# Temporal sums kept in PSUM and multiplied in rounded parts, in an attention and exponential-memory kernel

## The chip, the cores and the metric

The kernel runs on one core of a Trainium2 chip. The metric is the device time of one execution in microseconds (us). The engines named below are PE (TensorE, matrix products), DVE (VectorE), ACT (ScalarE), POOL (GpSimd) and SP (SyncE, which only issues DMAs here). PE, ACT and DVE reach PSUM, where products land; POOL works in SBUF alone in this kernel.

## The reference

32 sequences of 256 positions and 256 channels go through an attention block with residual, and then through a recurrent block with residual:

```
def _L0_cond_ref(query, key, value, braak_embed, braak_stages):
    bias = braak_embed[braak_stages][..., None]
    q = query + bias
    attn = jnp.einsum('bsd,btd->bst', q, key)
    attn = jax.nn.softmax(attn, axis=-1)
    return jnp.einsum('bst,btd->bsd', attn, value)
...
    ctx = causal_ema(x, tau_ctx)
    gate_in = jnp.concatenate([x, ctx], axis=-1)
    wg = jax.nn.sigmoid(jnp.einsum('btc,ec->bte', gate_in, Wg) + bg)
    gated = x * wg
    h1 = jax.nn.gelu(jnp.einsum('btc,hc->bth', x, Wn1) + bn1, approximate=False)
    mod = 0.5 + jax.nn.sigmoid(jnp.einsum('bth,dh->btd', h1, Wn2) + bn2)
    traces = jax.vmap(lambda tau, m: causal_ema(gated * m[..., None], tau))(tau_raws, jnp.moveaxis(mod, -1, 0))
    blend_w = jax.nn.softmax(blend, axis=0)
    temporal = jnp.einsum('dbtc,dc->btc', traces, blend_w)
    gate = jax.nn.sigmoid(jnp.einsum('btc,ec->bte', temporal, Wtemp) + btemp)
    soma = jax.nn.gelu(jnp.einsum('btc,ec->bte', x, Wsoma) + bsoma, approximate=False)
    out = jnp.einsum('btc,ec->bte', soma * gate, Wout)
...
x = x + _L0_cond_ref(x, fside, fside, braak_embed, itok)
x = x + _L1_cond_ref(x, ...)
```

`causal_ema` is the recurrence h = alpha h + b over positions. There are 32 of them (one for each tau), blended channel by channel into `temporal`.

## The kernel before

The 32 sequences are taken in 16 pairs; a tile such as `x2T` or `acc` holds 2 x 128 channels by 512 positions (two sequences of 256). Each engine has its own queue of instructions, written out by hand in a function `body(s, ...)`, and semaphores join them (`need(engine, semaphore, value)`). A body s does three things at once: the attention and the gates of pair s + 1 (flag `a`), the recurrence of pair s (`r`), and the output of pair s - 1 (`z`). Bodies run from s = -1 to 16; those from 1 to 14 have all three parts. Bodies 1 to 12 are a hardware loop of two bodies a turn, and the waits in it compare with registers.

The 32 recurrences are never run step by step. Positions are cut into chunks of 16 (`CH`). Inside a chunk, the influence of a position on the one j later is a product of modulations with powers of alpha: for j = 0 to 15, `near_unit` on PE (24 units, for j under 8 one for each half of the channels) writes a weight into one of two PSUM buffers `nearP`; `near_unit` on DVE multiplies it with the gated input into `acc` (j = 0) or into one of five buffers `prod`; `add(j)` on POOL adds that onto `acc`. PE's next near unit but one waits for DVE to have read its buffer.

Across chunks, `states` on PE sums the gated inputs with the weights `lv` into states at chunk ends, DVE's `weigh_states` blends them into `Hw` (four blocks of 4 chunks x 32 recurrences), and `far(k)` on PE multiplies `Hw` with powers of alpha (`read` for the chunks inside a half of a sequence, `carry` for what the first half hands to the second) into PSUM `recP[:, k]`:

```
pe.matmul(recP[:, k, at:at + HALF], Hw[:, 0, b, of], reads[0], start=True, stop=True)
pe.matmul(recP[:, k, at + HALF:at + P], Hw[:, 1, b, of], reads[1], start=True, stop=True)
pe.matmul(recP[:, k, at + P:at + S], Hw[:, 0, b, of], carry[:, :], start=True, stop=True)
...
```

ACT's `keep_far` copies the result to `farT` in SBUF, and POOL's `add_far` adds it to `acc` after `add(13)` (in the last body, where `a` is off, DVE does the additions for half of the channels, line 1051, and that of far, line 1055). In the next body `temporal` on PE multiplies `acc` with the weights `WtF` in float32 (line 766) into `tailP`; ACT takes the tanh, DVE `temporal_gate` multiplies with `soma`, and `gated_high` (ACT) and `gated_low` (DVE) split the result into a rounded part and the rest for `output`.

Most other products of PE work on such a rounded part and a rest in the format float32r: `thrice` issues three products (high x high, low x high, high x low; lines 649 to 651). `soma_sums` and `gate_sums` are built of it, with the weights of all of them packed into `WH` and `WL`, which ACT and DVE prepare once. `scores` (line 697), `states` (line 794), `far` (lines 843 to 848) and the transposes (line 721) are float32.

On SP, `load_next(s)` loads the inputs of pair s + 2: the keys when POOL's `keys_low` of the pair before is done, then queries, bias rows and keys by channel when `scores` of the pair before is done. POOL's `queries` waits for queries and bias.

Of the kernel before, what the change touches and what calls it, by code (L numbers as in the profile page):

```python
# [30 lines left out]
P = 128  # L31


def build(nc, x_pos, f_pos, x_chn, f_chn, stage, embed, blend, columns, rows, wn2, wt, weights, out):
# [13 lines left out]
    assert ST == 2  # L48
# [8 lines left out]

    def width(j):

        return max((CH - j + 1) // 2 * 2, HC)  # L60
# [3 lines left out]
    FAR_AFTER = 13  # L64
# [3 lines left out]
    with ExitStack() as ctx:  # L68
# [11 lines left out]
        def packed(at, tiles, n):  # L80
# [7 lines left out]
        assert WC == 4 * CT * D + CT * P  # L88
        WtF = sb("WtF", [P, CT, D])
# [18 lines left out]
        read = sb("read", [P, 2, REP, CH])  # L108
        carry = sb("carry", [P, P])
# [36 lines left out]
        farT = sb("farT", [P, CT, N])  # L146
# [11 lines left out]
        zeros = farT[:, 0, 0:S]  # L158
# [16 lines left out]
        stage_in, cols_in, blend_in, rows_in, wn2_in, w_in, wt_in = (  # L175
            sem(n) for n in ("stage_in", "cols_in", "blend_in", "rows_in", "wn2_in", "w_in", "wt_in"))
# [34 lines left out]
        far_ps, far_sb, far_pool = sem("far_ps"), sem("far_sb"), sem("far_pool")  # L211
        near_ps, near_dv, near_pool = sem("near_ps"), sem("near_dv"), sem("near_pool")
        half_dv, farhalf_dv = sem("half_dv"), sem("farhalf_dv")
# [33 lines left out]
        def _(sp):  # L247
# [31 lines left out]
            sp.dma_start(WtF[:, :, :].rearrange("p t d -> p (t d)"), wt).then_inc(wt_in, 16)  # L279
# [32 lines left out]
        def _(pool):  # L312
# [4 lines left out]
            pool.memset(read[:, :, :, :], 0.0).then_inc(c_zeros, 1)  # L317
            pool.memset(carry[:, :], 0.0).then_inc(c_zeros, 1)
# [25 lines left out]
            def body(s, n, a, r, z, pa, h):  # L344
                pr = 1 - pa

                def add(j):
# [4 lines left out]
                    if j == FAR_AFTER + 1:  # L352
                        need(pool, far_pool, s + 1)
                    elif j > 1:
                        need(pool, near_pool, s * NADD + j - 1)
# [5 lines left out]

                def add_far():

                    if not r:
                        return
                    T = CT if a else CT // 2
                    need(pool, far_sb, (s + 1) * 2)
                    need(pool, near_pool, s * NADD + FAR_AFTER)
                    pool.tensor_tensor(acc[:, pr, 0:T], acc[:, pr, 0:T], farT[:, 0:T, :], ALU.add)\  # L369
                        .then_inc(far_pool, 1)  # L370
# [35 lines left out]

                add(1)
# [5 lines left out]
                root()  # L413
                add(7)
                add(8)
                residual_beta()
                if n:
                    queries(s + 2)
# [7 lines left out]
                if n:  # L426
                    keys_low(s + 2)
# [900 lines left out]
```

## Time and profile before

| | us |
|---|---|
| median of 3 runs | 705.21 |
| lowest, highest | 701.56, 705.66 |
| profiled execution | 701.01 |
| its span, first to last instruction | 699.2 |
| granted clock of PE over the span | 0.975 of full speed |
| PE, DVE, POOL, ACT busy | 652.7, 516.7, 492.4, 323.7 |

A busy time is the sum of an engine's instructions. Products overlap one another on PE, so one product's duration says less than the distance between the starts of two.

### The profile page before, as it was taken

How to read it: one execution, taken by the hardware profiler on the slowest of the kernel's cores; microseconds unless marked ns; L12 is line 12 of the kernel's file. 1: busy time of each engine (PE TensorE's matmuls, PEld its weight loads, DVE VectorE, ACT ScalarE, POOL GpSimd, SP SyncE). 2: the span in 40 equal slices, each digit the busy share in tenths (PEclk: the TensorE clock that was granted, in tenths of full speed). 3: DMA queues.
4: the chain of work that ended last, by engine and by line, in shares of the span. 5: the costliest groups of instructions: out<-in, count | busy, mean ns of one | idle time of the engine just before them, and what ended most of it. 6: DMA issues, size and time to landing. Idle time of an engine off the chain costs nothing.

```text
span 699.2 us, 11978 instructions
## 1 busy us (share of the span) xinstructions
PE 652.7 (93%) x3722; PEld 548.2 (78%) x3722; DVE 516.7 (74%) x1001; ACT 323.7 (46%) x696; POOL 492.4 (70%) x349
## 2 busy tenths in 40 slices
PE   5386999999999999999999999999999999999964
PEld 3265779888887879888887879888887989888652
DVE  7767668687777768677776768677776778678963
ACT  2733273544536363544436364544537354553302
POOL 3214876968778695968878696968778696876640
PEclk9888999999999999999999999999999999999967
DMA  7303130220303120130313121030212121000000
GB/s 258 103 3 103 31 107 31 76 92 30 135 30 105 60 102 33 55 110 30 122 43 105 60 87 48 34 131 30 108 57 105 60 74 63 30 1 31 1 31 30
DMA packets 14638, 48.00 MB, mean 69 GB/s; under 512 B 1906, under 2 KB 2072, under 8 KB 14488
## 3 DMA queue, kind: packets, MB, share of 16 engines
q1 hardware_dynamic: 14616, 47.73, 19.3%
q8 instruction: 11, 0.18, 0.1%
q14 instruction: 11, 0.09, 0.0%
HBM read 39.30 MB, written 8.42 MB: 68 GB/s over the span
## 4 chain that ended last, share of the span: by engine, by line
PE 87%; DVE 6%; issue 3%; ACT 2%; POOL 0%; DMA 0%; POOLq 0%; DVEq 0%; SPq 0%
PE nearP L676 12%; PE tailP L651 8%; PE tailP L650 8%; PE tailP L649 8%; PE recP L794 8%; PE tailP L766 7%; PE attP L697 7%; PE attP L721 5%; PE attP L649 3%; PE attP L651 3%; PE attP L650 3%; PE recP L845 3%; PE recP L848 2%; PE recP L844 2%; PE attP L857 2%
## 5 line engine op out<-in xcount | busy, mean ns | idle before, releaser
L360 POOL TENSOR_TENSOR acc<-acc,prod 128x384 f32<-128x384 f32 (+14 forms) x240 | 287.8, 1199 | 89.3 <-DVE prod L1044 77.7
L1044 DVE TENSOR_TENSOR prod<-nearP,gT 128x384 f32<-128x384 f32 (+9 forms) x352 | 175.2, 517 | 95.0 <-PE nearP L676 93.7
L676 PE MATMUL nearP<-ms,near 128*128 128x256 f32 (+4 forms) x512 | 149.8, 369 | 9.6 <-DVE acc L1044 6.0
L676 PEld LDWEIGHTS nearP<-ms,near 128*128 128x128 f32 x512 | 87.1, 192 | 21.4 <-issue 7.6
L649 PE MATMUL tailP<-x2h,WH 128*128 128x512 f32 x192 | 82.8, 431 | 0.0
L651 PE MATMUL tailP<-x2l,WH 128*128 128x512 f32 x192 | 76.8, 400 | 0.0
L650 PE MATMUL tailP<-x2h,WL 128*128 128x512 f32 x192 | 76.6, 399 | 0.0
L697 PE MATMUL attP<-kT,xT 128*128 128x256 f32 x256 | 63.0, 392 | 3.2 <-POOL xT L331 3.2
L766 PE MATMUL tailP<-acc,WtF 128*128 128x512 f32 x128 | 63.0, 617 | 2.9 <-POOL acc L360 2.9
L794 PE MATMUL recP<-gn,lv 128*128 128x256 f32 x256 | 63.4, 380 | 0.6 <-ACT gn L476 0.6
L697 PEld LDWEIGHTS attP<-kT,xT 128*128 128x128 f32 x256 | 49.3, 197 | 10.7 <-issue 3.9
L527 ACT CAST x2h<-attP 128x512 fp32r<-128x512 f32 x32 | 19.1, 596 | 83.1 <-PE attP L721 78.9
L388 POOL TENSOR_TENSOR x2b<-x2n,gamma_beta 128x1024 f32<-128x1024 f32 x16 | 38.4, 2402 | 26.6 <-DVE y L1167 16.0
L337 POOL TENSOR_TENSOR knl<-kn,knh 128x1024 fp32r<-128x1024 f32 x16 | 38.4, 2403 | 21.5 <-ACT knh L452 21.5
L794 PEld LDWEIGHTS recP<-gn,lv 128*128 128x128 f32 x256 | 46.8, 190 | 5.7 <-issue 0.9
L377 POOL TENSOR_TENSOR rstd<-varE,negHalf 128x4 f32<-128x4 f32 x16 | 16.3, 1018 | 49.2 <-ACT varE L552 49.2
L591 ACT ACTIVATE mN<-attP 128x128 f32<-128x128 f32 x16 | 4.4, 277 | 90.5 <-PE attP L721 90.5
L650 PEld LDWEIGHTS tailP<-x2h,WL 128*128 128x128 f32 x192 | 36.5, 190 | 11.3 <-issue 3.8
L649 PEld LDWEIGHTS tailP<-x2h,WH 128*128 128x128 f32 x192 | 36.5, 190 | 10.7 <-issue 3.8
L369 POOL TENSOR_TENSOR acc<-acc,farT 128x1024 f32<-128x1024 f32 (+1 forms) x16 | 37.2, 2327 | 9.7 <-ACT farT L568 8.7
L651 PEld LDWEIGHTS tailP<-x2l,WH 128*128 128x128 f32 x192 | 36.4, 189 | 8.7
L766 PEld LDWEIGHTS tailP<-acc,WtF 128*128 128x128 f32 x128 | 22.7, 195 | 25.3 <-issue 22.0
(139 smaller groups left out, 1593.5 us busy)
## 6 DMA issues: line engine op xcount, KB each, us to landing
xT<-in_x_chn SPq DMA_DIRECT2D x16, 512.0 KB, 4.3
kT<-in_f_chn SPq DMA_DIRECT2D x16, 512.0 KB, 6.2
kn<-in_f_pos SPq DMA_DIRECT2D x16, 512.0 KB, 3.3
xn<-in_x_pos SPq DMA_DIRECT2D x16, 512.0 KB, 3.3
out<-y SPq DMA_DIRECT2D x16, 512.0 KB, 2.7
bias<-bias_rows SPq DMA_DIRECT2D x15, 256.0 KB, 5.4
prod<-in_weights SPq DMA_DIRECT2D x1, 1152.0 KB, 7.7
gamma_beta<-in_rows SPq DMA_DIRECT2D x1, 256.0 KB, 7.6
```

Of the source, the lines that this page charges most:

```text
L337: pool.tensor_tensor(knl[:, :, :, :], kn[:, :, :, :], knh[:, :, :, :].bitcast(F32), ALU.subtract).then_inc(knl_pool, 1)
L360: pool.tensor_tensor(d, d, src, ALU.add).then_inc(near_pool, 1)
L369: pool.tensor_tensor(acc[:, pr, 0:T], acc[:, pr, 0:T], farT[:, 0:T, :], ALU.add)\
L388: pool.tensor_tensor(x2b[:, pa].rearrange("p b t d -> p (b t) d"), x2n[:, :, :, :].rearrange("p b t d -> p (b t) d"), betaB.unsqueeze(1).t ...
L649: pe.matmul(dst, l[0], r[0], start=first, stop=False)
L650: pe.matmul(dst, l[1], r[0], start=False, stop=False)
L651: return pe.matmul(dst, l[0], r[1], start=False, stop=last)
L676: ins = pe.matmul(p[:, at:at + CHN * k], near[:, j, t * P:(t + 1) * P], ms[:, pr, :].rearrange("p (c k) -> p c k", k=CH)[:, :, 0:k], start ...
L697: ins = pe.matmul(attP[:, b, t * S:(t + 1) * S], qT[:, k, b, t * P:(t + 1) * P], kT[:, k, b, :], start=(k == 0), stop=(k == CT - 1))
L766: ins = pe.matmul(tailP[:, e, :], WtF[:, k, e * P:(e + 1) * P], acc[:, pa, k, :], start=(k == 0), stop=(k == CT - 1))
L794: ins = pe.matmul(recP[:, k, (m % 2) * D:(m % 2 + 1) * D], lv[:, b * ST + m * REP // CS, at:at + REP, :].rearrange("p c n -> p (c n)"), gn ...
L1044: dve.tensor_tensor(dst, src, gv, ALU.mult).then_inc(near_dv, 1)
```

## The change

What `far` leaves in PSUM stays there. In the next body DVE adds the accumulator onto it in place (`sum_far`), ACT copies the rounded part of the sum into `tailh` (`sum_high`), DVE the rest into `taill` (`sum_low`), and `temporal` multiplies these with the rounded and low parts of its weights by `thrice`. The weights of `temporal` move from their own tile into the packed ones. `keep_far`, `add_far`, `farT` and DVE's addition of far in the last body are gone. The chunks are regrouped over the four blocks of `Hw` (`SLOTS`): block 0 of a half now holds the whole half (the carry) and chunks 5 to 7, block 1 chunks 1 to 4, so that `far` needs four products for each sequence, of 80, 176, 64 and 48 columns, where it had five of 64, 64, 128, 64 and 64. The orders of all engines are written anew.

```diff
+    SLOTS = [0] + list(range(CS - REP + 1, CS)) + list(range(1, REP + 1))
...
-        assert WC == 4 * CT * D + CT * P
-        WtF = sb("WtF", [P, CT, D])
+        Wt = packed(4 * CT * D + CT * P, CT, D)
+        assert WC == 5 * CT * D + CT * P
...
+        FIRST = (REP - 1) * CH
+        late = sb("late", [P, FIRST + P])
+        early = sb("early", [P, CH + REP * CH])
+        carry = late[:, FIRST:]
...
-            sp.dma_start(WtF[:, :, :].rearrange("p t d -> p (t d)"), wt).then_inc(wt_in, 16)
...
+                def sum_high(k):
+
+                    if not z:
+                        return
+                    need(act, sum_dv, (s - 1) * 2 + k + 1)
+                    act.copy(tailh[:, k, :], recP[:, k, :]).then_inc(acch_sb, 1)
...
                     need(pe, g_dv, (s + 1) * 2)
-                    need(pe, far_sb, (s - 1) * 2 + b + 1)
+                    need(pe, accl_dv, (s - 1) * 2 + b + 1)
...
                     if e == 0:
-                        need(pe, near_pool, s * NADD)
-                        need(pe, far_pool, s)
+                        need(pe, accl_dv, s * 2)
...
                     for k in range(CT):
-                        ins = pe.matmul(tailP[:, e, :], WtF[:, k, e * P:(e + 1) * P], acc[:, pa, k, :],
-                                        start=(k == 0), stop=(k == CT - 1))
+                        ins = thrice(tailP[:, e, :], blocks(Wt, k, e), (tailh[:, k, :], taill[:, k, :]),
+                                     k == 0, k == CT - 1)
                     ins.then_inc(tg_ps, 1)
...
-                        pe.matmul(recP[:, k, at:at + HALF], Hw[:, 0, b, of], reads[0], start=True, stop=True)
-                        pe.matmul(recP[:, k, at + HALF:at + P], Hw[:, 1, b, of], reads[1], start=True, stop=True)
-                        pe.matmul(recP[:, k, at + P:at + S], Hw[:, 0, b, of], carry[:, :], start=True, stop=True)
-                        pe.matmul(recP[:, k, at + P:at + P + HALF], Hw[:, 2, b, of], reads[0],
+                        pe.matmul(recP[:, k, at:at + P - FIRST], Hw[:, 1, b, of], early[:, :], start=True, stop=True)
+                        pe.matmul(recP[:, k, at + P - FIRST:at + S], Hw[:, 0, b, of], late[:, :], start=True, stop=True)
+                        pe.matmul(recP[:, k, at + P + CH:at + S - FIRST], Hw[:, 3, b, of], early[:, CH:],
                                   start=False, stop=False, skip_group_check=True)
-                        ins = pe.matmul(recP[:, k, at + P + HALF:at + S], Hw[:, 3, b, of], reads[1],
+                        ins = pe.matmul(recP[:, k, at + S - FIRST:at + S], Hw[:, 2, b, of], late[:, 0:FIRST],
                                         start=False, stop=True, skip_group_check=True)
...
+                def sum_far(k):
+
+                    if not z:
+                        return
+                    if r or k < CT // 2:
+                        need(dve, near_pool, s * NADD)
+                    else:
+                        dve.wait_ge(half_dv, NADD)
+                    need(dve, far_ps, (s - 1) * 2 + k + 1)
+                    dve.tensor_tensor(recP[:, k, :], recP[:, k, :], acc[:, pa, k, :], ALU.add).then_inc(sum_dv, 1)
+
+                def sum_low(k):
+
+                    if not z:
+                        return
+                    need(dve, acch_sb, (s - 1) * 2 + k + 1)
+                    dve.tensor_tensor(taill[:, k, :], recP[:, k, :], tailh[:, k, :].bitcast(F32),
+                                      ALU.subtract).then_inc(accl_dv, 1)
```

How the orders move is shown by the instructions themselves, all from the first body of the loop (`x2` means two in a row; `REGISTER_ALU` and `ISA` set up waits and take part in no sum here). On PE, around the first half of `temporal`, this stood before:

```order
L676 MATMUL nearP<-ms,near 128x448
L225 REGISTER_ALU
L676 MATMUL nearP<-ms,near 128x448
L225 REGISTER_ALU
L766 MATMUL tailP<-acc,WtF 128x512 x2
L225 REGISTER_ALU
L721 MATMUL attP<-ident,prob 128x128 x4
L225 ISA
L721 MATMUL recP<-ident,gT 128x128 x4
```

and now (line 638 to 640 is `thrice`, 665 a near unit, 710 the transposes):

```order
L710 MATMUL recP<-ident,gT 128x128 x4
L228 REGISTER_ALU
L710 MATMUL attP<-ident,prob 128x128 x4
L228 REGISTER_ALU
L665 MATMUL nearP<-ms,near 128x448
L228 REGISTER_ALU
L665 MATMUL nearP<-ms,near 128x448
L710 MATMUL attP<-ident,prob 128x128 x4
L638 MATMUL tailP<-tailh,WH 128x512
L639 MATMUL tailP<-tailh,WL 128x512
L640 MATMUL tailP<-taill,WH 128x512
L638 MATMUL tailP<-tailh,WH 128x512
```

The transposes of the gated input (`gT`) and of both halves of `prob` now come ahead of `temporal`, and `temporal` reads the parts of the sum in place of `acc`.

On ACT, the head of the body, before:

```order
L467 ACTIVATE prob,rowsum<-attP,negmax 128x256 x2
L225 REGISTER_ALU
L467 ACTIVATE prob,rowsum<-attP,negmax 128x256 x2
L225 ISA
L483 ACT_TABLE_LOAD
L483 ACTIVATE soma<-tailP,cols 128x512
L225 REGISTER_ALU
L483 ACTIVATE soma<-tailP,cols 128x512
```

and now:

```order
L456 ACTIVATE prob,rowsum<-attP,negmax 128x256 x2
L228 ISA
L509 CAST tailh<-recP 128x512
L228 REGISTER_ALU
L456 ACTIVATE prob,rowsum<-attP,negmax 128x256 x2
L228 ISA
L472 ACT_TABLE_LOAD
L472 ACTIVATE soma<-tailP,cols 128x512
L228 REGISTER_ALU
L509 CAST tailh<-recP 128x512
L480 CAST probTh<-attP 128x512 x2
```

`sum_high` (line 509) stands once between the two steps of the softmax and once behind the table load and the first Gelu. On DVE the same stretch read before (lines 1044 for near units, 1063 for the row minimum):

```order
L1063 TENSOR_REDUCE negmax<-attP 128x2
L225 REGISTER_ALU x2
L1044 TENSOR_TENSOR acc<-nearP,gT 128x512
L225 REGISTER_ALU
L225 ISA
L1044 TENSOR_TENSOR prod<-nearP,gT 128x480
L225 REGISTER_ALU
L1044 TENSOR_TENSOR prod<-nearP,gT 128x480
L225 REGISTER_ALU x2
```

and now reads, with `sum_far` (line 1085) and `sum_low` (1092) between the near units (1027) and the second row minimum (1041):

```order
L1041 TENSOR_REDUCE negmax<-attP 128x2
L228 REGISTER_ALU x2
L1085 TENSOR_TENSOR recP<-recP,acc 128x512
L228 REGISTER_ALU x2
L1027 TENSOR_TENSOR prod<-nearP,gT 128x480
L1092 TENSOR_TENSOR taill<-recP,tailh 128x512
L228 REGISTER_ALU
L1027 TENSOR_TENSOR prod<-nearP,gT 128x480
L1092 TENSOR_TENSOR taill<-recP,tailh 128x512
```

None of the four passes was there before. On POOL the body began with the addition of the first product:

```order
L360 TENSOR_TENSOR acc<-acc,prod 128x64x15
L225 REGISTER_ALU
L225 ISA
L360 TENSOR_TENSOR acc<-acc,prod 128x64x14
L225 REGISTER_ALU x2
L360 TENSOR_TENSOR acc<-acc,prod 128x64x13
```

and now begins with `queries` (line 333), which stood behind `add(8)`:

```order
L228 ISA
L333 TENSOR_TENSOR xT<-bias,xT 128x1024
L228 ISA
L360 TENSOR_TENSOR acc<-acc,prod 128x64x15
L228 REGISTER_ALU
L228 ISA
L360 TENSOR_TENSOR acc<-acc,prod 128x64x14
```

`add_far` is gone, `keys_low` has moved from behind `add(14)` to behind `add(6)`, and `residual_beta` from behind `add(8)` to behind `add(11)`.

## Rows read from the trace of the kernel before

**Rows 1.** The chain that ended last, share of the span by engine.

```profile
PE 87%; DVE 6%; issue 3%; ACT 2%; POOL 0%; DMA 0%; POOLq 0%; DVEq 0%; SPq 0%
```

**Rows 2.** Busy time per engine in one full body and in the last.

```profile
328.23:367.79 39.56, 39.56 (x234) 33.68 (x233) 29.75 (x57) 19.56 (x43) 31.05 (x21) 1.00 0.21 73
...
644.90:680.50 35.60, 28.27 (x140) 22.24 (x139) 28.64 (x56) 8.24 (x20) 21.33 (x21) 0.86 0.04 16
```

**Rows 3.** PE in order of time, around both temporal steps of one body.

```profile
335.42 0.63 PE L676 MATMUL nearP<-ms,near 128*128 128x448 f32 x2
336.01 1.96 PE L766 MATMUL tailP<-acc,WtF 128*128 128x512 f32 x4
337.80 0.60 PE L721 MATMUL attP<-ident,prob 128*128 128x128 f32 x4
338.24 0.60 PE L721 MATMUL recP<-ident,gT 128*128 128x128 f32 x4
...
339.58 1.88 PE L766 MATMUL tailP<-acc,WtF 128*128 128x512 f32 x4
341.30 0.60 PE L721 MATMUL recP<-ident,gT 128*128 128x128 f32 x4
```

**Rows 4.** PE in order of time, one soma step.

```profile
332.15 0.39 PE L649 MATMUL tailP<-x2h,WH 128*128 128x512 f32 x1
...
333.56 0.62 PE L676 MATMUL nearP<-ms,near 128*128 128x512 f32 x2
```

**Rows 5.** PE in order of time, one far step and what follows.

```profile
325.76 0.33 PE L843 MATMUL recP<-read,Hw 128*128 128x64 f32 x2
...
327.91 0.48 PE L676 MATMUL nearP<-ms,near 128*128 128x256 f32 x2
```

**Rows 6.** The chain in order of time, a step of 256-column products.

```profile
310.27 1.73 PE recP L794 x8
```

**Rows 7.** Groups of DVE by line: busy us, mean ns | idle.

```profile
L1103 DVE SCALAR_TENSOR_TENSOR tailP<-tailP,soma 128x512 f32<-128x512 f32 x32 | 22.2, 694 | 26.3 <-ACT tailP L512 26.3
...
L1112 DVE TENSOR_TENSOR taill<-tailP,tailh 128x512 fp32r<-128x512 f32 x32 | 21.8, 682 | 1.3 <-ACT tailh L520 1.3
```

**Rows 8.** Groups of ACT by line, the same columns.

```profile
L520 ACT CAST tailh<-tailP 128x512 fp32r<-128x512 f32 x32 | 19.0, 595 | 11.8 <-DVE tailP L1103 11.8
```

**Rows 9.** All engines in order of time, from a body's first product.

```profile
328.23 1.89 PE L697 MATMUL attP<-kT,xT 128*128 128x256 f32 x8
...
330.15 0.69 DVE L1063 TENSOR_REDUCE negmax<-attP 128x2 f32<-128x512 f32 x1 [0.78 <-PE attP L697]
...
330.76 0.68 DVE L1044 TENSOR_TENSOR acc<-nearP,gT 128x512 f32<-128x512 f32 x1
...
332.84 0.48 ACT L467 ACTIVATE prob<-attP,negmax 128x256 f32<-128x256 f32 x1 [0.84 <-DVE negmax L1063]
...
333.88 1.28 ACT L483 ACT_TABLE_LOAD   x1
...
335.17 1.26 ACT L483 ACTIVATE soma<-tailP,cols 128x512 f32<-128x512 f32 x2
```

**Rows 10.** Groups of POOL by line, the same columns.

```profile
L360 POOL TENSOR_TENSOR acc<-acc,prod 128x384 f32<-128x384 f32 (+14 forms) x240 | 287.8, 1199 | 89.3 <-DVE prod L1044 77.7
...
L331 POOL TENSOR_TENSOR xT<-bias,xT 128x1024 f32<-128x1024 f32 x16 | 38.5, 2408 | 5.2 <-ACT bias L442 5.2
...
L369 POOL TENSOR_TENSOR acc<-acc,farT 128x1024 f32<-128x1024 f32 (+1 forms) x16 | 37.2, 2327 | 9.7 <-ACT farT L568 8.7
```

**Rows 11.** DMA issues: KB each, median us to landing.

```profile
bias<-bias_rows SPq DMA_DIRECT2D x15, 256.0 KB, 5.4
```

**Rows 12.** All engines in order of time, preparing the weights.

```profile
26.21 2.10 ACT L504 CAST WH<-prod 128x2304 fp32r<-128x2304 f32 x1
...
28.34 4.06 DVE L1079 TENSOR_TENSOR WL<-prod,WH 128x2304 fp32r<-128x2304 f32 x1 [0.55 <-ACT WH L504]
```

**Rows 13.** All engines in order of time, the last temporal step.

```profile
680.52 5.46 PE L766 MATMUL tailP<-acc,WtF 128*128 128x512 f32 x8 [2.86 <-POOL acc L360]
```

More of the change, by code:

```diff
@@ L31, with build @@
 P = 128
-def build(nc, x_pos, f_pos, x_chn, f_chn, stage, embed, blend, columns, rows, wn2, wt, weights, out):
+def build(nc, x_pos, f_pos, x_chn, f_chn, stage, embed, blend, columns, rows, wn2, weights, out):
     PAIRS, _, NB, ST, D = x_pos.shape
@@ L47, in build @@
     CS = P // CH
-    assert ST == 2
+    assert ST == 2 and CS == 2 * REP
     EPS = 1e-5
@@ L316, in _ @@
             pool.memset(zeros, 0.0).then_inc(c_zeros, 1)
-            pool.memset(read[:, :, :, :], 0.0).then_inc(c_zeros, 1)
-            pool.memset(carry[:, :], 0.0).then_inc(c_zeros, 1)
+            pool.memset(late[:, :], 0.0).then_inc(c_zeros, 1)
+            pool.memset(early[:, :], 0.0).then_inc(c_zeros, 1)
             pool.wait_ge(c_zero, 1)
@@ L405, in leaving @@
                                        ALU.mult).then_inc(lv_pool, 1)
+                if n:
+                    queries(s + 2)
                 add(1)
@@ L413, in body @@
                 root()
+                if n:
+                    keys_low(s + 2)
                 add(7)
                 add(8)
-                residual_beta()
-                if n:
-                    queries(s + 2)
                 add(9)
@@ L421, in body @@
                 add(11)
+                residual_beta()
                 add(12)
                 add(13)
-                add_far()
                 add(14)
-                if n:
-                    keys_low(s + 2)
                 add(15)
@@ L602, in body @@
                 exps(0)
+                sum_high(0)
                 exps(1)
                 soma_gelu(0)
-                soma_gelu(1)
-                temporal_tanh(0)
+                sum_high(1)
                 prob_high(0)
@@ L609, in body @@
                 first_constants()
+                soma_gelu(1)
+                temporal_tanh(0)
                 keep_gated(0)
-                gated_high(0)
                 temporal_tanh(1)
                 keep_gated(1)
+                gated_high(0)
                 gated_high(1)
+                squares(0)
                 x2_high(0)
@@ L836, in far @@
                         return
-                    HALF = REP * CH
-                    reads = [read[:, i].rearrange("p c k -> p (c k)") for i in range(2)]
                     need(pe, Hw_dv, (s + 1) * 4)
@@ L980, in _ @@
             for r in range(REP):
-                for i in range(2):
-                    if r + i > 0:
-                        dve.tensor_copy(read[r * NT:(r + 1) * NT, i, r, :], powers[r * NT:(r + 1) * NT, 1:1 + CH])
+                part = slice(r * NT, (r + 1) * NT)
+                dve.tensor_copy(early[part, (r + 1) * CH:(r + 2) * CH], powers[part, 1:1 + CH])
+                if r:
+                    dve.tensor_copy(late[part, (r - 1) * CH:r * CH], powers[part, 1:1 + CH])
             dve.tensor_copy(carry[0:NT, :], powers[0:NT, 1:1 + P]).then_inc(c_evenless, 1)
@@ L1208, in body @@
                 near_unit(0)
+                sum_far(0)
+                near_unit(1)
                 least(1)
                 first_constants()
-                near_unit(1)
+                sum_far(1)
                 near_unit(2)
+                sum_low(0)
                 near_unit(3)
+                sum_low(1)
                 near_unit(4)
@@ L1308 @@
     weights.append(padded(np.asarray(L1_cond_Wn1).T, D, P))
+    weights.append(np.asarray(L1_cond_Wtemp).T)
     arrays = {
```

112 lines of the change are left out of this document (41 added, 71 removed).

## Prediction

> **What bounds the kernel now.** I read the chain of waits first, because it says which engine ends last. PE holds 87% of it, DVE 6% [rows 1]. Then I asked for the busy time of one body of the loop (one pair of sequences). In the body that starts at 328.23 us PE is busy for all of its 39.56 us, at the full clock (granted share 1.00, the 2.4 GHz level), while DVE has 29.75 us of work, POOL 31.05 and ACT 19.56 [rows 2]. So in a full body a microsecond taken from PE's own stream is a microsecond saved, as long as nobody lets PE wait, and work put on DVE, ACT or POOL is free until it makes PE wait. There are 14 such bodies (s = 1 to 14), 554 us of the 699.2 us span. The last body with a recurrence, s = 15, is different: there PE has only 28.27 us of work in 35.6 us and DVE 28.64 [rows 2].
>
> I make the sum against the profiled execution, 701.01 us (span 699.2 and 1.8 around it). The median of the three runs, 705.21 (701.56 to 705.66), is 0.6% above it, and I move the result to the median by that ratio at the end.
>
> **Temporal step: less PE work.** Before, each half of `temporal` is two float32 products of 512 columns, which PE runs as two passes each. The first half runs from 336.01 to 337.80, 1.79 us, the second from 339.58 to 341.30, 1.72 [rows 3]. PE also loses time on the way in: the two near products ahead of the first half take 0.59 us (335.42 to 336.01) where two of 448 columns would take 0.41 at the rate of the next rows. After, each half is six products in rounded format, the same form as `soma_sums`, which takes 1.41 us for six products of 512 columns (332.15 to 333.56, 0.235 each) [rows 4]. Two halves: 3.51 - 2.82 = 0.69, with the entry 0.18 more: **0.87 us per body**. The way in could also stay as it is, then it is 0.69.
>
> The Trainium skill (TensorE: Matmul & The Clock Gate, The mechanism) speaks against this: a weight load overlaps running products only when it goes to another row group of the array, and all loads here use the whole array. By it, every one of the twelve new products would pay its load as well. The soma rows do not agree: products follow each other at 0.235 us although each brings its own weights.
>
> The Trainium skill (FP8 and Floating Point Precision, TensorE Precision Notes) counts four passes for true float32, so that three products would cost three quarters: as an estimate 1.29 us for the half that takes 1.72. The measured 1.41 us of soma stands against that and decides.
>
> **Far step: four products for five.** A far step is ten float32 products of 64 and 128 columns, 384 columns for each of the two sequences, and takes 2.15 us (325.76 to 327.91) [rows 5]: 0.215 each, hardly dependent on the columns. Where products have 256 columns, eight passes take 1.73 us, 0.216 a pass or 0.43 a product [rows 6]. So a float32 product costs 0.215 up to about 128 columns and then grows with them. The new step has, for each sequence, 80, 176, 64 and 48 columns: three at 0.215 and one at 176/256 of 0.43, 0.30, together 0.94 against 1.07. Two sequences and two far steps: **0.55 us per body**. Bounds: 0.86 if the wide one cost 0.215 too, and 0.0 if it cost 0.43 and the partly overlapping writes cost something; I take the column rate, as it lies between two measured widths.
>
> PE's own work per body falls by 0.87 + 0.55 = 1.42 us, from 39.56 to 38.14.
>
> **New work on DVE and ACT.** `sum_far` is a DVE pass over 512 columns that reads and writes PSUM like `temporal_gate` (694 ns), `sum_low` is like `gated_low` (682 ns) [rows 7]; two of each put 2.75 us on DVE, 29.75 to 32.5 of 38. `sum_high` is a cast like `gated_high` (595 ns) [rows 8] and takes the place of `keep_far`, equal on ACT. The total fits. The place is the question: all four DVE passes stand at the start of the body, where DVE already follows PE closely, and `turn_gated` and `temporal` now wait for them.
>
> I follow the chain from the first scores product (time 0) with the steps of the old body [rows 9]. DVE starts `least(0)` at 1.92 (330.15 - 328.23), and successive passes start 0.61 apart (330.15, 330.76). New order: `least(0)` 1.92, near 2.53, `sum_far(0)` 3.14, near 3.75, `least(1)` 4.36, done 5.05. ACT then needs 1.04 for the two exponentials (332.84 to 333.88), 1.29 for the table load that stands before the Gelu (333.88 to 335.17), 0.63 for `soma_gelu(0)` (two take 1.26), and only then comes `sum_high(1)`, 0.595: done at 8.65 with the handovers. `sum_low(1)` adds 0.68: 9.4. `temporal(0)` waits for it. PE gets there at 7.78 in the old body (336.01 - 328.23); without the slow entry and with three groups of four transposes moved ahead of it, 0.44 each (337.80 to 338.24), at 8.92. So **PE waits about 0.5 us per body**. `turn_gated(0)` needs only `sum_low(0)`, about 6.8, and PE comes at 7.2: no wait. Behind the waiting `temporal(0)` in PE's queue stands everything else, so the 0.5 is not made up. Bounds: 0 (the handovers and `soma_gelu` shorter, entry to temporal still slow) and, if DVE's later passes fall behind too and near products wait for their buffer, 1.4. Followed on with the same steps, DVE ends near unit 9 at 16.1, and PE wants its buffer for unit 11 at 16.2; later units have 0.4 to 0.5 us. No second wait, then, but a thin cover; I take 0.5.
>
> **POOL and the queues.** `add_far` (2.33 us a body) goes away. `queries(s+2)` moves to the head of POOL's body. It waits for the bias rows, whose load SP issues only after `scores(1)`, about 4.2 us into the body plus up to 0.8 of issuing; median landing is 5.4 us [rows 11], so it starts at about 10. Behind it stand all fifteen additions. From there POOL has 15 x 1.20 + 3 x 2.41 (`queries`, `keys_low`, `residual_beta`) + 1.0 for `root` = 26.3 us [rows 10], done at 36.3, or some 38 with a wait of up to 2 us for the variance. The next body begins at 38.6 and its `sum_far(0)` wants the last addition 3.1 us later: over 3 us to spare, cost nothing. `keys_low` moves up, so SP loads the next keys earlier and they no longer stand ahead of the bias; nobody waits for less. The separate load of the temporal weights goes into the packed one; nothing waits for either today.
>
> **Ends.** The packed weights grow from 2304 to 2816 columns: the cast grows from 2.10 to 2.56 us, the subtraction from 4.06 to 4.96 [rows 12], both on the path: +1.36 once. Body 0 has far but no temporal: -0.5. In body 15 the four new passes come onto a DVE that sets the pace there, +2.4, less the 0.7 of the addition of far that DVE did for half the tiles; at the very end the two additions of far (up to 2.3 us by POOL) are off the path but sum, cast and subtraction (2.0 us) are on it. The last temporal step, eight passes in 5.46 us partly at the lower clock [rows 13], becomes twelve passes of half the length or less. I put the tail at 0, between -2 and +2.
>
> **Sum:** 14 x (1.42 - 0.5) = 12.9, plus 0.5, minus 1.36: **12.0 us** saved, 689.0 against 701.0, a ratio of 0.983; on the median **693 us**.
>
> **Rivals.**
> (a) PE does not wait at `temporal(0)`: 14 x 1.42 + 0.5 - 1.4 = 19 us, 686 on the median. For it: the 0.5 is a difference of two sums of some ten terms. Against: the table load lies in the chain with its full 1.29.
> (b) DVE gives the gain back: with 32.5 us of work in 38 and PE only tenths behind it, waits of 1.0 to 1.4 per body spread over near units would leave 0 to 0.4 per body, 700 to 706. For it: near units share two PSUM buffers. Against: none waits in the old body for long.
> (c) Slower: POOL holds DVE. If the load of the bias lands so late that the last addition misses `sum_far(0)`, DVE stops, and PE with it. It decides from a lateness of 3 us on; at 5 us later (a landing of over 10 us) each body loses 2 us more, 14 x 2 = 28 us of which 12 are covered: 721. No DMA row here shows such a landing.
> (d) The change does not do what it says: the rounded products pay their loads, 0.11 each (a transpose, 0.44/4). Twelve more times 0.11 make temporal 4.14 for 3.69, and the body 0.4 us longer with the wait: 712. This is what the overlap rule would do; soma's rows are against it.
>
> **Chances.** Forecast 0.50 (its own range 689 to 698), (a) 0.15, (b) 0.27, (c) 0.05, (d) 0.03. About 1% (7 us) is what a measurement can tell from no change. Faster by more: most of the forecast (0.45), all of (a), a little of (b) (0.05): 0.65. Slower: (c), (d): 0.08. The rest, 0.27, is within 1%. The range has to reach (a) at the low end and most of (b) at the high end: 685 to 704.
>
> **What would show it.** Right: a body of about 38.6 us; PE idle before the first temporal product by some 0.5 us, released by DVE's `sum_low`; the six products of a half in 1.41 us; a far step in 1.9 us; POOL's first addition 12 us into the body. Wrong: an idle PE at near units in mid-body (b), DVE waiting for POOL at `sum_far(0)` (c), products of temporal more than 0.25 us apart (d), or no idle time before temporal at all (a).

## The result and the profile after

The changed kernel takes **683.89 us** (median of 4 runs, 683.45 to 683.93) where the kernel before took 705.43 in the same comparison: ratio 0.9704, 95% interval 0.9675 to 0.9733. That is faster, as forecast, but 9.1 us below the forecast of 693 and 1.1 us below the lower end of the range. The profiled execution took 683.86 us, span 682.1.

The chain that ended last, share of the span by engine, answers to [rows 1]:

```profile
PE 83%; DVE 8%; ACT 4%; issue 4%; DMA 0%; POOLq 0%; DVEq 0%; SPq 0%; POOL 0%
```

PE still ends last, with a little more of DVE and ACT: the new wait, as will be seen. Busy time per engine (PE, PEld, DVE, ACT, POOL, then PE's granted clock) in one body, in all 14 full bodies, and in the last stretch, answers to [rows 2]:

```profile
318.74:357.37 38.63, 38.44 (x231) 33.87 (x230) 31.63 (x62) 19.81 (x43) 28.76 (x20) 1.00 0.22 75
87.01:627.75 540.74, 538.14 (x3195) 474.28 (x3194) 442.88 (x855) 276.11 (x587) 397.77 (x278) 1.00 0.21 70
627.75:682.10 54.35, 37.34 (x174) 30.82 (x173) 36.42 (x73) 13.24 (x34) 18.08 (x19) 0.79 0.05 20
```

The body takes 38.63 us, where 39.56 stood before [rows 2] and 38.64 is what the sum's 0.92 a body gives. PE is busy for 38.44 of it. Cut at the same places, the two profiled executions divide so:

| stretch | before | after | change | forecast |
|---|---|---|---|---|
| head, to the start of body 1 | 90.88 | 87.01 | -3.87 | +0.86 |
| 14 bodies | 554.02 | 540.74 | -13.28 | -12.9 |
| body 15 and the end | 54.30 | 54.35 | +0.05 | 0 |

So the loop and the tail did what was forecast. The head did not.

PE in order of time in that body: its first product, the temporal step, and one of its two far steps (x2 are the two passes of one float32 product). It answers to [rows 3] and [rows 5].

```profile
318.74 1.96 PE L686 MATMUL attP<-kT,xT 128*128 128x256 f32 x8
...
328.13 0.50 PE L638 MATMUL tailP<-tailh,WH 128*128 128x512 f32 x1 [0.19 <-DVE taill L1092]
...
329.63 0.62 PE L665 MATMUL nearP<-ms,near 128*128 128x448 f32 x2
330.09 0.41 PE L638 MATMUL tailP<-tailh,WH 128*128 128x512 f32 x1
...
331.49 0.34 PE L665 MATMUL nearP<-ms,near 128*128 128x384 f32 x1
...
345.24 0.35 PE L826 MATMUL recP<-early,Hw 128*128 128x80 f32 x2
345.43 0.50 PE L827 MATMUL recP<-late,Hw 128*128 128x176 f32 x2
345.77 0.33 PE L828 MATMUL recP<-early,Hw 128*128 128x64 f32 x2
...
346.14 0.41 PE L826 MATMUL recP<-early,Hw 128*128 128x80 f32 x2
```

The first temporal product starts 9.39 us after the body's first product (328.13 - 318.74), released by `sum_low`; the forecast said 9.4. Its row shows only 0.19 us of idle time, since the end of the product ahead of it is modelled; what the wait is worth is read from experiment 3. The halves take 1.50 and 1.40 us. A far step begins at 345.24 and its second sequence at 346.14, 0.90 us for four products; the 176-column product takes 0.34 (345.77 - 345.43; forecast 0.30).

The new passes by line: busy us, mean ns, and the idle time ahead of them with what ended it, against [rows 7]; POOL's `queries`, with the wait at its head, answers to [rows 10].

```profile
L1085 DVE TENSOR_TENSOR recP<-recP,acc 128x512 f32<-128x512 f32 x32 | 22.1, 691 | 2.5 <-PE recP L830 2.3
...
L1092 DVE TENSOR_TENSOR taill<-recP,tailh 128x512 fp32r<-128x512 f32 x32 | 22.0, 686 | 17.4 <-ACT tailh L509 17.3
...
L333 POOL TENSOR_TENSOR xT<-bias,xT 128x1024 f32<-128x1024 f32 x16 | 38.4, 2397 | 97.4 <-DMA bias<-bias_rows 92.2
```

`sum_far` cost 691 ns and `sum_low` 686, where the passes that they were priced by cost 694 and 682. `sum_far` doesn't wait for POOL: of the 2.5 us of idle time ahead of it, 2.3 end with PE. POOL's 92.2 us of waiting for bias rows, 15 times, costs nobody a wait.

And the head, DVE and POOL in order of time, beside [rows 12]. A "near weight" is one of the sixteen passes in body -1 that prepare `near`, the weights of the near units; each reads two tiles of SBUF, and so does the subtraction that makes `WL`. First the kernel before:

```profile
47.86 7.45 DVE L1019 SCALAR_TENSOR_TENSOR near<-wrep,y,near 128x256 fp32r<-128x256 f32 x8
...
27.46 2.52 POOL L331 TENSOR_TENSOR xT<-bias,xT 128x1024 f32<-128x1024 f32 x1
48.96 2.41 POOL L337 TENSOR_TENSOR knl<-kn,knh 128x1024 fp32r<-128x1024 f32 x1 [18.97 <-ACT knh L452]
51.34 2.50 POOL L403 TENSOR_TENSOR lv<-mN,leave 128x1024 f32<-128x1024 f32 x1
```

and the changed one:

```profile
21.55 2.82 DVE L987 TENSOR_SCALAR prod<-prod,woMean 128x256 f32<-128x256 f32 x2
...
26.98 0.87 DVE L1002 SCALAR_TENSOR_TENSOR near<-wrep,y,near 128x256 fp32r<-128x256 f32 x2
28.73 3.09 DVE L1057 TENSOR_TENSOR WL<-prod,WH 128x2816 fp32r<-128x2816 f32 x1 [0.89 <-ACT WH L493]
...
34.68 6.75 DVE L1002 SCALAR_TENSOR_TENSOR near<-wrep,y,near 128x256 fp32r<-128x256 f32 x6
...
46.59 4.35 DVE L1002 SCALAR_TENSOR_TENSOR near<-wrep,y,near 128x256 fp32r<-128x256 f32 x8
...
21.58 2.38 POOL L333 TENSOR_TENSOR xT<-bias,xT 128x1024 f32<-128x1024 f32 x1 [7.16 <-DMA bias<-bias_rows]
35.05 2.36 POOL L339 TENSOR_TENSOR knl<-kn,knh 128x1024 fp32r<-128x1024 f32 x1 [11.10 <-ACT knh L441]
37.37 2.58 POOL L378 TENSOR_TENSOR x2b<-x2n,gamma_beta 128x1024 f32<-128x1024 f32 x1
45.54 2.36 POOL L393 TENSOR_TENSOR lv<-mN,leave 128x1024 f32<-128x1024 f32 x1 [5.58 <-ACT mN L580]
```

The subtraction that makes `WL` takes 3.09 us for 2816 columns; before, 2304 columns took 4.06 [rows 12]. Look at what POOL does: its pass at 21.58 is over at 23.96, and its next begins at 35.05. Nothing of POOL lies beside `WL`, where in the kernel before the pass at 27.46 ran until 29.98. The last eight near weights take 4.35 us for 7.45: one POOL pass lies over their first 1.3 us, where two lay wholly beside them. The six near weights at 34.68 do lie beside two POOL passes and take 1.1 us each; the two at 26.98, with POOL idle, take 0.43 each. And the two passes at 21.55, which lie beside POOL's moved `queries`, take 2.82 us (0.62 in the kernel before, with POOL idle), though each reads only one tile and a column.

### The profile page after: what moved, and what is told of

It is laid out like the page before. It is cut to its first block, busy times and chain, and to the rows that moved or that the text cites. A ratio compares the mean times of both kernels' runs of the same rounds, so it can differ in the third digit from the quotient of the medians.

```text
span 682.1 us, 11881 instructions
## 1 busy us (share of the span) xinstructions
PE 638.5 (94%) x3658; PEld 556.2 (82%) x3658; DVE 545.7 (80%) x1064; ACT 327.8 (48%) x696; POOL 456.7 (67%) x333
## 4 chain that ended last, share of the span: by engine, by line
PE 83%; DVE 8%; ACT 4%; issue 4%; DMA 0%; POOLq 0%; DVEq 0%; SPq 0%; POOL 0%
PE nearP L665 11%; PE tailP L638 11%; PE tailP L639 10%; PE tailP L640 10%; PE attP L686 7%; PE recP L780 7%; PE attP L638 3%; PE attP L639 3%; PE attP L640 3%; PE attP L710 3%; PE recP L827 3%; PE attP L839 2%; PE recP L826 2%; PE recP L830 2%; DVE taill L1092 2%
## 5 line engine op out<-in xcount | busy, mean ns | idle before, releaser
L1027 DVE TENSOR_TENSOR prod<-nearP,gT 128x384 f32<-128x384 f32 (+9 forms) x352 | 177.0, 515 | 13.9 <-PE nearP L665 13.1
L665 PE MATMUL nearP<-ms,near 128*128 128x256 f32 (+4 forms) x512 | 152.8, 374 | 8.2 <-DVE acc L1027 4.3
L333 POOL TENSOR_TENSOR xT<-bias,xT 128x1024 f32<-128x1024 f32 x16 | 38.4, 2397 | 97.4 <-DMA bias<-bias_rows 92.2
L638 PE MATMUL tailP<-x2h,WH 128*128 128x512 f32 x192 | 77.5, 404 | 0.0
L1192 DVE TENSOR_TENSOR_SCAN tailP<-alphaX,tailP 128x256 f32<-128x256 f32 x64 | 40.6, 680 | 30.1 <-PE tailP L640 30.1
L541 ACT ACTIVATE prob<-tailP 128x256 f32<-128x256 f32 x64 | 23.9, 379 | 82.5 <-PE tailP L640 82.5
L564 ACT ACTIVATE attP<-attP,cols 128x512 f32<-128x512 f32 x16 | 10.6, 662 | 87.6 <-PE attP L839 87.6
L456 ACT ACTIVATE prob<-attP,negmax 128x256 f32<-128x256 f32 x64 | 29.7, 470 | 44.9 <-DVE negmax L1041 44.9
L1133 DVE TENSOR_TENSOR Hw<-recP,wrep 128x512 f32<-128x512 f32 x64 | 43.8, 684 | 5.3 <-PE recP L780 5.2
L638 PE MATMUL tailP<-WH,tailh 128*128 128x256 f32 x128 | 40.7, 318 | 2.8 <-DVE taill L1109 2.8
```

The costliest lines, as they stand in the source:

```text
L333: pool.tensor_tensor(qT[:, :, :, :], bias[:, :, :].unsqueeze(1).to_broadcast([P, CT, NB, S]), xT[:, :, :, :], ALU.subtract).then_inc(q_poo ...
L638: pe.matmul(dst, l[0], r[0], start=first, stop=False)
L665: ins = pe.matmul(p[:, at:at + CHN * k], near[:, j, t * P:(t + 1) * P], ms[:, pr, :].rearrange("p (c k) -> p c k", k=CH)[:, :, 0:k], start ...
L1027: dve.tensor_tensor(dst, src, gv, ALU.mult).then_inc(near_dv, 1)
L1133: dve.tensor_tensor(Hw[:, 2 * k:2 * k + 2, b, :], recP[:, k, :].rearrange("p (m d) -> p m d", d=D), wrep[:, :].unsqueeze(1).to_broadcast([ ...
L1192: dve.tensor_tensor_scan(v, alphaX[:, 0:1].to_broadcast([P, S]), v, 0.0, ALU.mult, ALU.add).then_inc(scan_dv, 1)
```

## The experiments

Two theories for the head. **A:** a DVE pass that reads two tiles of SBUF runs slower while POOL runs a pass; in the kernel before, POOL's passes lay beside the subtraction and beside the last eight near weights, both on the path, and the new order of POOL and ACT moved them away. **B:** the order of POOL and ACT in the head has no part in it, and the head is shorter for another reason. In what follows "body 1 begins" is the start of the body's scores products in the chain of waits (91.05 in the kernel before, 87.17 in the changed one, 0.17 and 0.16 later than the cuts of the table above).

**1. The changed kernel with the old order in the head.** In body -1 alone, POOL adds beta first and ACT rounds the keys last, as before; the loop is untouched.

```diff
+                first = isinstance(s, int) and s == -1
+                if first:
+                    residual_beta()
                 if n:
                     queries(s + 2)
...
-                residual_beta()
+                if not first:
+                    residual_beta()
...
-                if n:
+                if n and not first:
                     keys_high(s + 2)
...
+                if first:
+                    keys_high(s + 2)
```

> The kernel after, with only the first body (s = -1, no recurrence yet) of POOL and ACT in the old order: POOL adds beta to the residual first, then forms the queries and the low keys; ACT rounds the keys last. Theory A (shared reads): in the kernel before, POOL's passes fell together with DVE passes that read two SBUF tiles (the low weights, 4.06 us for 2304 columns; the eight near weights, 7.45 us), and in the kernel after they do not (3.09 us for 2816 columns; 4.35 us); that, and not the recurrence, shortened the part ahead of body 1 from 90.9 to 87.0 us. Then the low weights go back to some 4.5 to 5 us, the eight near weights to about 7.4, body 1 begins 4 to 5 us later and the whole takes about 688 us, with bodies of 38.63 us as now. Theory B (new order of PE and DVE in the first two bodies shortened the head): the time stays at 684 us.

Measured: 689.5 us (686.81 to 690.75, 6 runs), ratio to the kernel before 0.9805 (0.978 to 0.983). The same rows as above, of this kernel:

```profile
21.50 0.62 DVE L994 TENSOR_SCALAR prod<-prod,woMean 128x256 f32<-128x256 f32 x2
...
26.19 2.97 DVE L1009 SCALAR_TENSOR_TENSOR near<-wrep,y,near 128x256 fp32r<-128x256 f32 x2
29.08 5.22 DVE L1064 TENSOR_TENSOR WL<-prod,WH 128x2816 fp32r<-128x2816 f32 x1
...
37.16 2.46 DVE L1009 SCALAR_TENSOR_TENSOR near<-wrep,y,near 128x256 fp32r<-128x256 f32 x6
...
49.32 7.41 DVE L1009 SCALAR_TENSOR_TENSOR near<-wrep,y,near 128x256 fp32r<-128x256 f32 x8
...
26.42 2.46 POOL L378 TENSOR_TENSOR x2b<-x2n,gamma_beta 128x1024 f32<-128x1024 f32 x1 [12.04 <-DVE x2n L1130]
28.84 2.52 POOL L333 TENSOR_TENSOR xT<-bias,xT 128x1024 f32<-128x1024 f32 x1
50.41 2.37 POOL L339 TENSOR_TENSOR knl<-kn,knh 128x1024 fp32r<-128x1024 f32 x1 [19.05 <-ACT knh L445]
52.75 2.50 POOL L393 TENSOR_TENSOR lv<-mN,leave 128x1024 f32<-128x1024 f32 x1
```

Of the DVE passes shown, those with a POOL pass beside them are slow and those with none are fast, and they have changed places: the two at 21.50 went from 2.82 to 0.62, the six near weights from 6.75 to 2.46, the last eight (one POOL pass over their start, now two) from 4.35 to 7.41, `WL` from 3.09 to 5.22. The last two are on the path, 5.2 us together, and body 1 begins at 91.71 instead of 87.17. The bodies are the same, 38.62. Theory A holds, for passes that read one tile as well, and B falls. With the old order the head is 0.66 us longer than in the first profile of the kernel before (91.71 against 91.05), where the forecast had +0.86; but it is 1.47 shorter than in the second profile of that kernel (experiment 6), so this agreement is within the scatter.

What the company costs can be read off too. A pass that starts beside a POOL pass loses about what is left of that pass: `WL` starts 2.28 us before POOL's `queries` is over here and takes 2.13 us longer, in the kernel before 1.64 us before it and 1.50 us longer (2.56 alone, experiment 2), and in the changed kernel the two passes at 21.55 start 2.41 us before it and take 2.20 us longer. In experiments 2 and 3 other passes of the weights meet `queries` and lose 2.2 and 2.0 us. A near unit of DVE, which reads one of its inputs from PSUM, loses nothing: 0.64 us beside `queries` here (at 59.64), 0.65 in the kernel before with POOL idle (at 58.22).

The Trainium skill (SBUF — State Buffer, Who interferes with whom) says that a DVE instruction with two SBUF inputs contends with a GpSimd instruction that reads SBUF, since both use one read interface. The trace agrees: 0.41 us a near weight without a POOL pass beside it (2.46 for six), 1.1 to 1.5 with one (6.75 for six, 2.97 for two).

**2. The kernel before with the new order in the head.** The same edit the other way round: in body -1 of the kernel before, `queries` and `keys_low` come first on POOL and `keys_high` moves up on ACT.

```diff
+                first = isinstance(s, int) and s == -1
+                if first:
+                    queries(s + 2)
+                    keys_low(s + 2)
...
-                if n:
+                if n and not first:
```

> The converse: the kernel before, with only the first body of POOL and ACT in the new order. Theory A: low weights about 2.5 us for 2304 columns, the eight near weights about 4.4, body 1 begins at 86 to 87 us in place of 90.9, the whole is 4 to 5 us shorter (some 697 against 701 in the profile), bodies of 39.56 us as before. Theory B: no change.

Measured: 697.33 us (695.76 to 701.47, 7 runs), ratio 0.9918 (0.9898 to 0.9937), in a comparison in which the kernel before took 702.88, as for experiments 1, 3 and 4. The rows of the head:

```profile
28.34 2.56 DVE L1086 TENSOR_TENSOR WL<-prod,WH 128x2304 fp32r<-128x2304 f32 x1 [0.45 <-ACT WH L508]
...
48.02 4.36 DVE L1026 SCALAR_TENSOR_TENSOR near<-wrep,y,near 128x256 fp32r<-128x256 f32 x8
```

The 4.06 us of [rows 12] hold 1.50 us of contention: alone the pass takes 2.56. Bodies stay at 39.55. The median falls by 5.5 us, as theory A said, but the profiled execution does not bear that out in full: it is the slowest of the seven, 701.47 us. In it body 1 begins 2.12 us earlier (88.93 against 91.05), and the gain is lost again at the end. There the last temporal step and the products around it found PE at the lower clock for longer. PE in stretches of 5 us from the start of body 15 on (granted clock in the third column from the end), this kernel:

```profile
672.80:677.80 5.00, 2.62 (x12) 0.50 0.00 0
677.80:682.80 5.00, 4.51 (x6) 0.50 0.00 0
682.80:687.80 5.00, 2.17 (x7) 0.84 0.00 0
```

In the first profile of the kernel before, the stretches that answer to them, 2.2 us later, were granted 0.50, 0.59 and 1.00. From the same DVE pass at the start of body 15 the end took 57.0 us here (642.66 to 699.7) and 54.3 there. What the head alone is worth on the kernel before is so 2.12 us against its first profile, 4.25 against its second (body 1 begins at 93.18 there, experiment 6), and 5.5 with the end by the medians; the runs don't separate these.

**3. The wait at `temporal(0)` taken away.** The changed kernel with `sum_high(1)` ahead of `soma_gelu(0)` on ACT, so that `sum_low(1)` no longer stands behind the table load and the Gelu.

```diff
-                soma_gelu(0)
                 sum_high(1)
+                soma_gelu(0)
```

> The kernel after, with one line moved on ACT: the rounded part of the second half of the sum is copied before the first Gelu and its table load, not behind them. In the kernel after PE waits at the first temporal product, which starts 9.39 us into the body. Theory (the table load and the Gelu lie in that chain): the copy ends 1.9 us earlier, the low part follows DVE's near unit at about 8.0, PE is there at 8.9 and does not wait: bodies of about 38.2 us, 677 to 678 us in all. Rival (DVE's four passes set it, not ACT): the first temporal product starts at 9.2 or later and the time stays above 682. A third possibility: the Gelu, now 0.6 us later, holds the temporal product instead: a gain of at most 0.3 us a body, 680.

Measured: 677.22 us (676.72 to 677.38, 5 runs), ratio 0.9632 (0.9612 to 0.9651). PE in order of time around one temporal step:

```profile
392.50 1.96 PE L686 MATMUL attP<-kT,xT 128*128 128x256 f32 x8
...
430.67 1.96 PE L686 MATMUL attP<-kT,xT 128*128 128x256 f32 x8
...
439.64 0.48 PE L638 MATMUL tailP<-tailh,WH 128*128 128x512 f32 x1
```

8.97 us after the body's first product and no wait, where it was 9.39 with one. A body takes 38.17 us (430.67 - 392.50), 0.46 less: the wait was worth what the prediction said, 0.5, and 8.97 is when PE arrives (8.92 said).

**4. The old far products.** The changed kernel with the five products of the kernel before for each sequence.

```diff
-    SLOTS = [0] + list(range(CS - REP + 1, CS)) + list(range(1, REP + 1))
+    SLOTS = list(range(CS))
...
-                        pe.matmul(recP[:, k, at:at + P - FIRST], Hw[:, 1, b, of], early[:, :], start=True, stop=True)
-                        pe.matmul(recP[:, k, at + P - FIRST:at + S], Hw[:, 0, b, of], late[:, :], start=True, stop=True)
+                        pe.matmul(recP[:, k, at:at + HALF], Hw[:, 0, b, of], reads[0], start=True, stop=True)
+                        pe.matmul(recP[:, k, at + HALF:at + P], Hw[:, 1, b, of], reads[1], start=True, stop=True)
+                        pe.matmul(recP[:, k, at + P:at + S], Hw[:, 0, b, of], carry[:, :], start=True, stop=True)
```

> The kernel after, with the old grouping of chunks and the five far products for each sequence (64, 64, 128, 64, 64 columns). If a far product costs PE 0.215 us up to 128 columns and the step lies wholly on the path: a far step of 2.15 us against 1.86 now, bodies of 38.63 + 0.55 = 39.2 us, 692 us in all. Rival: the four products gain less than their count says, because the 176-column one and the writes onto the same columns cost more: bodies below 38.9, under 688 us.

Measured: 692.84 us (692.13 to 695.18, 5 runs), ratio 0.9863 (0.984 to 0.9886). PE in order of time:

```profile
400.86 1.95 PE L684 MATMUL attP<-kT,xT 128*128 128x256 f32 x8
...
410.24 0.50 PE L636 MATMUL tailP<-tailh,WH 128*128 128x512 f32 x1 [0.18 <-DVE taill L1092]
...
440.10 1.95 PE L684 MATMUL attP<-kT,xT 128*128 128x256 f32 x8
```

A body takes 39.24 us (440.10 - 400.86), 0.61 more than with four products. The wait at `temporal(0)` is the same, 9.38 us into the body.

**5. The far products alone.** The kernel before with the regrouped chunks (the edit above, turned round) and nothing else.

> The kernel before with the regrouping of the far step alone (four products where there were five; the temporal products and the path of the far part as before). By the reading of the five-product run (0.61 us a body is the far step's share of 0.93) bodies take 38.95 us and the time is 702.9 less 15 times 0.61, 693.8. If the products are worth what the rows of the kernel before said (2.15 us to 1.88, and the 176-column pieces cheaper), 0.55: 39.01 us and 694.6. If instead the far step is worth only its own products there, 0.29 us, because TensorE then waits for what comes next, bodies take 39.27 us and the time is 698.5.

Measured: 695.87 us (691.0 to 698.6, 6 runs), ratio 0.9885 (0.9849 to 0.9921), in a second comparison in which the kernel before took 703.33.

```profile
404.12 1.89 PE L701 MATMUL attP<-kT,xT 128*128 128x256 f32 x8
...
411.90 1.96 PE L770 MATMUL tailP<-acc,WtF 128*128 128x512 f32 x4
...
443.09 1.89 PE L701 MATMUL attP<-kT,xT 128*128 128x256 f32 x8
```

A body takes 38.97 us (443.09 - 404.12), 0.59 less than before, and `temporal` starts 7.78 us into it, as it did before. So the two parts add: 0.59 or 0.61 for far, 0.32 for temporal with its wait (39.56 - 39.24), together the 0.93 measured. The time is 2 us above the 693.8 that was expected. In the profiled execution the end is long: 56.0 us (638.13 to 694.1, from the same DVE pass as in experiment 2), where the two profiles of the unchanged kernel have 54.3 and 54.1; the last temporal step takes 6.48 us there, for 5.46 [rows 13], with PE at the lower clock for longer as in experiment 2. Body 1 begins at 92.55, not 91.05: the head is late as in the next run, and 0.63 earlier than there, about what body 0's own far step gains.

**6. The kernel before, profiled once more**, unchanged.

> The kernel before, unchanged, for a second profile of it. Its runs lie between 701.0 and 705.9 us. If what differs from run to run is the tail, where TensorE is granted the lower of its two clocks for a few microseconds, then body 1 begins at 90.9 us and the bodies take 39.56 us as in the first profile, whatever the time of this run, and the last stretch (54.3 us there) alone differs. If it is the head, with VectorE and GpSimd passes meeting differently, the start of body 1 moves by as much as the time.

Measured: 702.89 us, 1.88 more than the first profiled execution. Body 1 begins at 93.18, 2.13 later; bodies take 39.55, and what is left for the end is 54.2 (701.1 - 93.18 - 14 x 39.55), as before. It is the head, then, and not the tail that I expected. But the reason that I gave for that case is the smaller part of it: the passes of POOL meet the same passes of DVE, and overlap one of them for longer. PE in two stretches of the head, and DVE in order of time:

```profile
16.00:20.00 4.00, 1.09 (x8) 1.00 0.94 292
20.00:26.00 6.00, 5.26 (x24) 0.51 0.27 99
...
26.26 0.87 DVE L1126 SCALAR_TENSOR_TENSOR x2n<-attP,rowinv,xn 128x256 f32<-128x256 f32 x2 [1.58 <-PE attP L651]
27.06 2.97 DVE L1019 SCALAR_TENSOR_TENSOR near<-wrep,y,near 128x256 fp32r<-128x256 f32 x2
29.95 4.69 DVE L1079 TENSOR_TENSOR WL<-prod,WH 128x2304 fp32r<-128x2304 f32 x1
```

From 20 to 26 us PE was granted 0.51 of its clock, the 1.2 GHz level, where the first profile has 1.00. Ahead of that it was busy 1.09 of 4 us here and 1.56 there. The attention products of body -1 end late, `x2n` (their result with the residual) waits 1.58 us for them, the near weights and POOL's addition of beta follow, and `WL` starts at 29.95 instead of 28.34. It then takes 4.69 us instead of 4.06, because POOL's `queries`, which also comes late, is over only at 32.22. So the same program has heads that differ by 2 us. At the end of `WL` it is 2.24: 1.61 behind the step with the lower clock, and 0.63 because the two engines' passes then overlap for longer. Why the clock fell in one execution and not in the other, no run shows.

**7. A POOL pass moved away from the last eight near weights.** Experiment 3 with one wait more: in body -1 POOL makes `lv` only when the near weights are written.

```diff
                     if not r:
                         pool.wait_ge(c_leave, 1)
+                        pool.wait_ge(c_near, CH)
```

> e2_sum_high_first, with one wait more: in body -1 alone GpSimd makes lv only when VectorE has written all sixteen near weights, so that no GpSimd pass of two tiles runs beside near x8 (in the run without the wait near x8 takes 4.36 us and lv, 2.37 us, lies over its first 1.3 us). Theory A (a VectorE pass that reads two tiles runs slower while a GpSimd pass runs): near x8 falls to about 3.0 us, which is 8 times the 0.37 us that one takes where GpSimd is idle; the chain there runs through near x8, so body 1 begins about 1.4 us earlier and the time is 675.8. Rival (near x8 is slow there for a reason of its own, such as its sixteenth operand coming late): near x8 stays at 4.3 us and the time at 677.2. If lv is then late for the recurrence of body 0, that shows as a wait of TensorE there and gives some of it back.

Measured: **675.1 us** (674.77 to 675.34, 5 runs), ratio 0.9596 (0.9569 to 0.9623) in the comparison of experiment 5, the best version here. DVE and POOL in order of time, and PE from 52 to 60 us:

```profile
46.59 3.24 DVE L1003 SCALAR_TENSOR_TENSOR near<-wrep,y,near 128x256 fp32r<-128x256 f32 x8
...
49.97 2.35 POOL L394 TENSOR_TENSOR lv<-mN,leave 128x1024 f32<-128x1024 f32 x1 [10.05 <-DVE near L1003]
...
52.00:60.00 8.00, 7.53 (x30) 0.79 0.28 94
```

The eight passes fall from 4.36 to 3.24 us, 1.12 less, by an edit that touches nothing but the moment of one POOL pass: theory A again. That is 0.41 us for each pass, as for the six of experiment 1; the 0.37 of the expectation was too low. Body 1 begins 2.36 us earlier (84.88 against 87.24), twice that. The rest is PE's clock. PE stands idle until DVE has finished, and comes back at the lower level. In experiment 3 the products after that pause follow each other 0.43 us apart from 53.65 to 58.77 in the chain, here from 52.66 to 55.65, and the eight microseconds were granted 0.79 where they had 0.57.

## Why the prediction was wrong, step by step

**The loop was right, by its own steps.** PE ends every full body; far is worth 0.59 to 0.61 us a body (0.55 said); the wait at `temporal(0)` is 0.46 (0.5 said), it comes where the chain of DVE and ACT put it, and goes when that chain is shortened (experiment 3). The temporal step is worth 0.32 with the wait, so 0.78 without it, for 0.87: its first half takes 1.50 us and not 1.41 (1.49 in experiment 3, where it doesn't wait). Sum 0.93 for 0.92.

**The step that failed is "Ends".** The working took the subtraction's 4.06 us [rows 12] as the price of 2304 columns, scaled it to 4.96 and called the result +1.36 once. The row was a price with POOL beside it; alone that pass takes 2.56 us (experiment 2), and in the changed kernel 3.09 for 2816, 1.87 less than the working had. The larger part stands in no term of "Ends" at all: the last eight near weights, taken as unchanged without a word, fell from 7.45 to 4.35 us, 3.10 less. The paragraph on POOL in the same working said that `queries` moves to the head of POOL's body and `keys_low` up, and weighed that for full bodies only. In body -1 the same moves take POOL's passes off the two DVE passes that the start waits for. Head: +0.86 forecast, -3.87 measured against the first profile of before, 4.7 us; the two passes together make 4.97. With the old order put back in the head alone, both passes are slow again and 4.54 us of the head come back (experiment 1).

**The second error is the move to the median.** The forecast for a profiled execution, 689.0, was raised by 4.0 us to 693, since the median of before lay 0.6% above its own profile. The changed kernel's median is 0.03 us from its profile, and its runs lie within 0.5 us. Experiment 6 shows one source of the old kernel's scatter: the step that fed `x2n` got the lower clock, and `WL` waited for DVE behind it. In the changed kernel PE is at the lower clock for part of that step as well (0.72 granted from 20 to 26 us), but `WL` waits for ACT there (0.89 us idle ahead of it), and body 1 begins at 87.17; experiment 3's profile, granted 1.00 in that stretch, has 87.24. That this is why the changed kernel's runs agree so well is argued, not tried, and it can't be all: the seven runs of experiment 2, with the same order in the head, lie 5.7 us apart. The two errors, 4.7 and 4.0, make up 8.7 of the 9.1 us.

**The rivals.** (a) fell as a mechanism, since PE does wait at `temporal(0)`; its 686 came nearer to the time for another reason. (b) no near unit waits for long; PE is busy 38.44 of 38.63. (c) `sum_far` doesn't wait for POOL. (d) products of `temporal` are 0.23 us apart in the second half (1.40 for six) and 0.25 in the first, where (d) wanted more than 0.25. In the second half each weight load takes 0.19 us and starts with the product ahead of it. The Trainium skill's rule on the overlap of weight loads, as the prediction cites it (TensorE: Matmul & The Clock Gate, The mechanism), is so not borne out for these twelve products either.

## What to carry to other kernels

A duration read from a trace is the duration beside what ran then: before it is scaled, look at what the engine's neighbour did in the same microseconds, above all for DVE passes that read and write SBUF alone while POOL runs. In this kernel the price of the company was about what was left of POOL's pass. When a change writes orders anew, follow them through the first body as well as through the loop, for there the waits are other ones. And where runs scatter, find the place of the scatter before a forecast is moved by it: the change may remove it.

## What the hardware showed unexpectedly

- DVE and POOL beside each other: two near weights took 2.97 us instead of 0.87, six 6.75 instead of 2.46, the subtraction of 2816 columns 5.22 instead of 3.09, two passes with one tile of input each 2.82 instead of 0.62. POOL's passes of 1024 columns took 2.36 to 2.58 us in all of these places, so that DVE alone paid, with about the rest of the POOL pass that it met.
- A delay of 1.12 us on DVE while PE stands idle cost 2.36 us, because PE came back at the lower clock and stayed there longer (experiment 7).
- The end of a run differs by 2.7 us between two profiles with the same work in it, with PE at the lower clock for longer in one (experiment 2 against the first profile of the kernel before).
